# A graph kernel's f32 segment sums with the two matmul operands exchanged, and two small transposes added

## The diff under test

In `odd_rows` and `even_rows` the two operands change places. Before, W (125 x 125) or a weighted one-hot (128 x 125) was loaded as the weights and 64 columns of feature rows streamed; now the 64 columns of feature rows are the weights and the 125 columns stream. The sum comes out turned, 64 x 125; ScalarE copies it to a new SBUF tile `wide`, and one PE product with the identity turns it back to 125 x 64 in another part of the same PSUM bank, from where VectorE takes it as before.

```diff
+        wide = sb("wide", [D, 2, BN], F32)
...
 # VectorE, rows_stats
-                    e.wait_ge(ow_used, LR * (i + 1))
-                    mark(evr, e.scalar_tensor_tensor(Z[:, 0, :], PS[0:BN, 6, 0:D], ci[:, bass.ds(2 * i, 1)], at(XS, 2 * i),
+                    e.wait_ge(even_done, i + 1)
+                    mark(evr, e.scalar_tensor_tensor(Z[:, 0, :], PS[0:BN, 6, P:P + D], ci[:, bass.ds(2 * i, 1)], at(XS, 2 * i),
...
-                    mark(odr, e.scalar_tensor_tensor(Z[:, 1, :], PS[0:BN, 7, 320:320 + D], ci[:, bass.ds(2 * i + 1, 1)], at(XS, 2 * i + 1),
+                    mark(odr, e.scalar_tensor_tensor(Z[:, 1, :], PS[0:BN, 7, 448:448 + D], ci[:, bass.ds(2 * i + 1, 1)], at(XS, 2 * i + 1),
...
 # ScalarE
+            def even_out(i):
+                e.wait_ge(ow_used, LR * (i + 1))
+                need(e, even_done, i)
+                e.activation(wide[:, 0, :], PS[0:D, 6, 0:BN], ACT.Copy).then_inc(even_flat, 1)
+
+            def odd_out(i):
+                e.wait_ge(odd_summed, i + 1)
+                need(e, odd_done, i)
+                e.activation(wide[:, 1, :], PS[0:D, 7, 320:320 + BN], ACT.Copy).then_inc(odd_flat, 1)
...
                     if g == SPLIT and not first:
                         e.wait_ge(at_stored[1], 16 * i)
-                        e.wait_ge(odd_done, i)
+                        odd_out(i - 1)
                     counts_out(i, g)
+                    if g == 21:
+                        even_out(i)
...
 # PE, odd_rows
+                    need(e, odd_flat, i)
                 for h in range(h0, h1):
-                    ins = e.matmul(PS[0:BN, 7, 320:320 + D], W[0:BN, h, :], Y[:, h, :], start=h == 0, stop=h == NB - 1)
+                    ins = e.matmul(PS[0:D, 7, 320:320 + BN], Y[:, h, :], W[0:BN, h, :], start=h == 0, stop=h == NB - 1)
...
+            def odd_turned(i):
+                e.wait_ge(odd_flat, i + 1)
+                need(e, odd_taken, i)
+                e.matmul(PS[0:BN, 7, 448:448 + D], wide[:, 1, :], ident_f[0:D, 0:D], start=True, stop=True).then_inc(odd_done, 1)
+
+            def even_turned(i):
+                e.wait_ge(even_flat, i + 1)
+                need(e, even_taken, i)
+                e.matmul(PS[0:BN, 6, P:P + D], wide[:, 0, :], ident_f[0:D, 0:D], start=True, stop=True).then_inc(even_done, 1)
...
 # PE, even_rows
-                    ins = e.matmul(PS[0:BN, 6, 0:D], OHW[:, t, :], G[:, t, :], start=t == 0, stop=t == BT - 1)
+                    ins = e.matmul(PS[0:D, 6, 0:BN], G[:, t, :], OHW[:, t, :], start=t == 0, stop=t == BT - 1)
...
 # PE, build_turn
+                    if g == SPLIT + 1 and not first:
+                        odd_turned(i - 1)
...
+                    if g == 23:
+                        even_turned(i)
```

More of the change, by code:

```diff
@@ L294, in build @@
         key_made, key_tr, keys_out, kpf_used = sem("key_made"), sem("key_tr"), sem("keys_out"), sem("kpf_used")
-        odd_done, even_taken, odd_taken = sem("odd_done"), sem("even_taken"), sem("odd_taken")
+        odd_summed, odd_flat, odd_done, odd_taken = sem("odd_summed"), sem("odd_flat"), sem("odd_done"), sem("odd_taken")
+        even_flat, even_done, even_taken = sem("even_flat"), sem("even_done"), sem("even_taken")
         dot_ready = sem("dot_ready")
@@ L1134, in _ @@
             e.wait_ge(ow_used, LR * TURNS)
-            e.wait_ge(odd_done, TURNS)
+            e.wait_ge(odd_summed, TURNS)
             e.wait_ge(dot_ready, 2 * TURNS)
@@ L1328, in _ @@
                 turned_out(TURNS - 1, 1, n)
+            odd_out(TURNS - 1)
             deviation(TURNS - 1, 1)
@@ L1459, in odd_rows @@
                     e.wait_ge(w_out, DG * (i + 1))
+                    need(e, odd_flat, i)
                 for h in range(h0, h1):
-                    ins = e.matmul(PS[0:BN, 7, 320:320 + D], W[0:BN, h, :], Y[:, h, :], start=h == 0, stop=h == NB - 1)
+                    ins = e.matmul(PS[0:D, 7, 320:320 + BN], Y[:, h, :], W[0:BN, h, :], start=h == 0, stop=h == NB - 1)
                 if h1 == NB:
-                    ins.then_inc(odd_done, 1)
+                    ins.then_inc(odd_summed, 1)
+            def odd_turned(i):
[6 more added lines that the diff above has]
+                e.matmul(PS[0:BN, 6, P:P + D], wide[:, 0, :], ident_f[0:D, 0:D], start=True, stop=True).then_inc(even_done, 1)
             def even_rows(i, r):
                 if r == 0:
-                    need(e, even_taken, i)
+                    need(e, even_flat, i)
                 e.wait_ge(rows_in[r], 16 * tiles_of(r) * (i + 1))
@@ L1506, in _ @@
                 odd_rows(TURNS - 1, NB * n // NTB, NB * (n + 1) // NTB)
+            odd_turned(TURNS - 1)
             e.wait_ge(tr_out, 2 * NTB * TURNS)
```

## The program it belongs to

```python
def _L0_gnn_ref(weight, ps_w, review_feat, cj, ci, src, dst):
    feat = weight * cj
    pa = jax.nn.sigmoid(review_feat @ ps_w.T)
    msg = pa * feat[src]
    h = jax.ops.segment_sum(msg, dst, num_segments=weight.shape[0])
    return h * ci
...
x = _layernorm(x + _L0_gnn_ref(x, ps_w, edge_attr_64, node_vec1, node_vec1_n2, src, dst), axis=-1)
```

## Baseline

| | us |
|---|---|
| median of 3 runs | 2412.21 (2407.16 to 2447.64) |
| profiled execution, its own time | 2427.41 |
| its span | 2425.8 |
| PE matmul busy | 2056.0 (85%) |
| PE weight load busy | 1734.6 (72%) |
| VectorE busy | 1587.7 (65%) |
| ScalarE busy | 1035.3 (43%) |
| POOL busy | 1060.5 (44%) |

### One profiled run, no edit

How to read it: one execution, slowest core, us unless ns; L and a number is a source line. 1 busy time by engine, 2 the same in 40 slices (tenths; PEclk the granted TensorE clock), 3 DMA queues, 4 the chain that set the end, 5 groups by cost and what they waited for, 6 DMA issues and landing times.

```text
span 2425.8 us, 58263 instructions
## 1 busy us (share of the span) xinstructions
PE 2056.0 (85%) x19090; PEld 1734.6 (72%) x19090; DVE 1587.7 (65%) x4597; ACT 1035.3 (43%) x2106; POOL 1060.5 (44%) x946
## 2 busy tenths in 40 slices
PE   1049778999999777899998887989999999999898
PEld 1048767888888777888888787885555555899555
DVE  6688899888888899988888888731123310143323
ACT  0036676666666677666666575640111100010111
POOL 4646777666666777766666666500000000000011
PEclk9996888666666899766668686669999999999999
DMA  4423444333333334333334242329888798877785
GB/s 115 113 47 117 127 122 135 111 111 112 112 111 110 116 114 133 113 112 112 111 112 137 87 136 87 92 85 337 271 271 271 247 306 287 272 240 212 249 282 150
DMA packets 235424, 387.22 MB, mean 160 GB/s; under 512 B 63091, under 2 KB 172170, under 8 KB 228585
## 3 DMA queue, kind: packets, MB, share of 16 engines
q1 hardware_dynamic: 202918, 352.42, 44.9%
q0 software_dynamic: 32448, 34.04, 6.9%
HBM read 299.84 MB, written 86.43 MB: 159 GB/s over the span
## 4 chain that ended last, share of the span: by engine, by line
PE 63%; DVE 19%; issue 8%; ACT 4%; DMA 2%; POOL 2%; DVEq 1%; SPq 0%; ACTq 0%; POOLq 0%
PE PS L1602 22%; PE PS L1461 14%; PE PS L1452 6%; PE PS L1473 6%; PE PS L1439 6%; PE PS L1442 4%; DVE OHW L652 3%; PE PS L1599 3%; DVE KWH L636 3%; DVE KOH L626 2%; DVE LOH L626 2%; PE PS L1547 2%; ACT pairs L1281 1%; DVE ea L589 1%; POOL G L896 1%
## 5 line engine op out<-in xcount | busy, mean ns | idle before, releaser
L896 POOL DMA_INDIRECT G<-y_dram,srcc x850 | 949.9, 1118 | 446.8 <-issue 280.2
L1252 ACT ACTIVATE pairs<-PS 128x500 fp8e4<-128x500 f32 (+1 forms) x650 | 396.6, 619 | 490.0 <-PE PS L1442 247.6
L1602 PE MATMUL PS<-ring,XB 125*128 125x500 fp8e4 (+1 forms) x2600 | 558.6, 370 | 2.3 <-DMA ring<-at_dram 2.3
L1439 PE MATMUL PS<-KOH,LOH 128*128 128x100 f16 x3125 | 443.7, 246 | 119.5 <-DVE KWH L636 71.9
L1461 PE MATMUL PS<-Y,W 125*125 125x64 f32 x2500 | 475.6, 363 | 0.0
L1461 PEld LDWEIGHTS PS<-Y,W 125*125 125x125 f32 x2500 | 455.0, 279 | 0.0
L1602 PEld LDWEIGHTS PS<-ring,XB 125*128 125x128 f16 x2600 | 255.9, 99 | 257.2 <-issue 9.3
L1439 PEld LDWEIGHTS PS<-KOH,LOH 128*128 128x128 f16 x3125 | 325.5, 128 | 146.1 <-issue 83.8
L984 POOL DMA_DIRECT2D out<-OUTS x12 | 15.9, 1324 | 833.0 <-DVE OUTS L851 778.2
L1281 ACT ACTIVATE pairs<-PS 125x1024 fp8e4<-125x1024 f32 (+1 forms) x350 | 327.1, 935 | 38.9 <-PE PS L1452 38.0
L1452 PE MATMUL PS<-ident_b,pairs 128*128 128x128 bf16 x2500 | 259.6, 261 | 96.1 <-ACT pairs L1281 93.6
(11 more groups left out here) (215 smaller groups left out, 1608.4 us busy)
## 6 DMA issues: line engine op xcount, KB each, us to landing
ring<-at_dram SPq DMA_DIRECT2D x240, 640.0 KB, 4.7
ea<-edge_attr SPq DMA_DIRECT2D x52, 1088.0 KB
at_dram<-pairs SPq DMA_DIRECT2D x50, 800.0 KB
a_dram<-pairs SPq DMA_DIRECT2D x50, 768.0 KB
ring<-a_dram SPq DMA_DIRECT2D x60, 640.0 KB, 4.4
G<-y_dram,srcc POOLq DMA_INDIRECT x850
ring<-at_dram SPq DMA_DIRECT2D x20, 320.0 KB, 2.9
a_dram<-pairs SPq DMA_DIRECT2D x50, 32.0 KB
```

Source lines behind the costliest of these rows:

```text
L896: e.indirect_dma_start(out=to, out_offset=None, in_=table, in_offset=bass.IndirectOffsetOnAxis(ap=index, axis=axis)).then_inc(s, 16)
L1252: e.activation(to, frm, ACT.Copy, scale=CSC, saturate=False).then_inc(cnt_out, 1)
L1439: ins = e.matmul(PS[:, g % 2, at], LOH[:, t, :], KOH[:, t, :], start=True, stop=True)
L1602: ins = e.matmul(sums, XB[:, PLANE[p], h, 0:P], at_unit[0:BN, s, 0:n, k, 0:BN], start=h == 0, stop=h == NB - 1)
```

## On the chip

The kernel now needs 4.8% less time.

The kernel after took 2305.03 us (median of 4 runs, 2299.15 to 2307.58), the kernel before 2423.62 us in the same comparison (4 runs, 2407.16 to 2447.64): ratio 0.9519, 95% interval 0.9469 to 0.9568, faster by 4.8%. Where some executions of the kernel before lay more than 1.5% above its fastest, as beside the experiments, the ratio leaves these slow ones out, so it shows less gain than the two medians do. The profiled execution after took 2307.58 us by its own time, with a span of 2305.6 us, against 2425.8 us before.

A forecast was written before the change was run, and what follows sets the result against it. In the build, PE at half clock in the odd rows bounds some turns, VectorE the others at 54 us. Savings of 74 us over 24 turns and 8 us in the last odd rows: 2412 - 82 = 2330 us, range 2275 to 2405.

The forecast's parts named there:

- The bound: Build: PE at half clock sets some turns in the odd rows' f32 products; VectorE, 95% busy, sets the others, 54 us.
- The products: f32 products of odd and even rows: the exchange saves nothing in them, and costs at most some ns a record more.
- The clock: Odd rows: with 125 columns streamed the clock rises early and does not stay at half speed for their length.
- the turn: Build: 58.3 us a turn falls to 55.2, saving 24 x 3.1 = 74 us.
- the 1.2 us: Each build turn: allowance above VectorE's 54 us for low clock before the rise and the two small copies and turns.
- The second term: Last turn's odd rows, alone behind the build: of 19 us of PE on average some 8 should go.
- The other side: Clock independent of streamed columns; stream, copies and turns cost 1 to 2 us a turn: about 2445 us; slower by over 2%: 0.05.

## Looking back

### Why the prediction was right on the cause and short on the size

The measured time was 2305 us; forecast were 2330 us, with 2275 to 2405 as the range. The gain came nearly all from TensorE's clock: with 125 streamed columns instead of 64 in each f32 product of the odd rows, the mean granted clock of the build rose from 0.74 to 0.89, PE left the path, and a turn went from 58.2 to 54.0 us. The gain itself was missed by more than the time: 82 us were forecast and 119 measured (2423.62 to 2305.03). The forecast started from 2412 us, the median of three executions, 11 us under the one of the comparison, and that helped it by luck.

**The bound: right.** The prediction said that part of the turns were set by PE at half clock (1.2 GHz) in the odd rows' f32 products, and the others by VectorE at about 54 us a turn. Before the change the odd rows were 21.0% of the chain of waits through the build, the largest piece; after it 2.9%, and the turns took 54.0 us. With 48 of the 50 odd products of a turn left out as well they took 53.9, so PE's odd rows no longer set them. That VectorE does is read from its busy time, 95%, and from its one-hots' 37% of the chain; no run made its work shorter.

**The products: no cheaper, right.** The prediction said that the exchange saves nothing in the products at a given clock and may add a few ns. At half clock a record took 209 to 210 ns before and after, at full clock (2.4 GHz) it went from 110 to 118. The load record did shrink, from a median of 189 to 136 ns at full clock, but it lay beside the running products. The prediction's reason, that the 64-column stream hides behind the wide load, fits one side: 128 streamed columns beside 125 weight columns cost 113 ns. What sets the 110 to 118 ns stays open, for with 125 columns streamed the record took 118 ns with 64 weight columns and 115 with 128. The Trainium skill, "TensorE: Matmul & The Clock Gate", section "Step-by-step: what each phase is for", says that a load takes time by its column count and runs while the product before it streams. By that rule, narrower weights give a shorter load and no shorter product here, and the traces agree: with 128-column weights put back into the changed kernel it took 2302 us.

**The clock: right, and it is the main cause.** The prediction said that the clock would rise early in the odd rows once they stream 125 columns instead of 64. In one stretch entered at half clock it was full 5 us after the first odd-row product; in the kernel before it stayed at half through such a stretch, over 25 us with PE never idle. In the whole trace before, 16 stretches at half clock lasted 34 us or more; after, the longest lasts 14 us. The proof is the kernel before with each product's 64 columns streamed twice and nothing exchanged: 2300.7 us, the whole gain. In the odd rows of the kernel before PE was busy 10 us of 10 by the profile, at a clock of 0.50. The Trainium skill, "TensorE: Matmul & The Clock Gate", section "Part 1: The HAM clock gate (the "warmup" mystery)", says that the gate sets the clock by how busy PE has been of late. If that is read as the busy time of the profile, the odd rows of the kernel before would have run at full clock and the exchange would have had nothing to gain there; the trace shows otherwise, and the measurement decides.

**Where it acts: the odd rows.** With only the odd rows exchanged the kernel took 2299 us, with only the even rows 2414 us, no measurable difference to before. The even rows come later in the turn and mostly ran at full clock already: in the trace before, their records took 147 ns on average (249.2 us for 1700), those of the odd rows 190.

**The size: the term that was mis-sized is the turn.** The forecast took 58.3 us a turn before and 55.2 after, 54 of VectorE's floor and 1.2 for low clock before the rise and for the added copies and turns, and so 74 us for 24 turns. Measured were 58.2 before, 54.0 after and 102 us. The step that failed is the 1.2 us: short half-clock stretches were still there, and so were the copies and turns, but they cost nothing that shows, since they pass beside VectorE, 95% busy. With 48 of the 50 odd products of a turn left out, the mean clock of the build is back at 0.73 and the turns still take 53.9 us. Without the 1.2 us the same sum gives 24 x (58.3 - 54) = 103 us. The second term, 8 us for the last turn's odd rows, which were thought to stand alone behind the build, was measured as 8 us for them (23.8 to 15.6 us from the first to the last) and 8 more in the last turn ahead of them, 74.1 to 65.8 us from its key product on. They don't stand alone, though: with them nearly all left out, the time from the last key product to the passes was 87.4 us instead of 89.0, since ScalarE's copies of the counts fill their place. The passes, which the forecast left out, gave 2 us.

**The other side did not come.** A clock that does not depend on the streamed columns, with 1 to 2 us more a turn for the wider stream and the added copies and turns, was priced at 2445 us. The clock does depend on them, and the added work on PE is small: the 50 records of each of the two turns back took 14.3 and 10.7 us of PE time in all.

### What to carry to other kernels

Where PE is busy all the time, read the granted clock of that stretch before counting its instructions: here a stretch with no idle time ran at half clock for over 25 us, and its records cost 210 ns instead of 110. In an f32 product with some 125 weight columns and only 64 streamed ones, the stream could be made twice as long for 3 to 8 ns a record at full clock; exchanging the operands is one way, and streaming the same columns twice was as good here and needs no copy and no turning back. What such a gain is worth ends where the next engine sets the pace, here at about 54 us a turn, and slack beside that floor swallows both leftover half clock and small added work.

### What the runs showed of the hardware that was not expected

Streaming each product's 64 columns twice, the second time for nothing, made the kernel faster: four executions of 2297 to 2306 us, against seven of 2372 to 2462 us before (ratio 0.9617, 0.9503 to 0.9731). Doubling the streamed columns from 64 to 128 beside a 125-column f32 weight load left the record at full clock nearly as long: 14 records took 1.58 us in that kernel, 113 ns each, against 110.

The kernel before is also the less steady one. Among its own executions the time follows the mean granted clock of the whole execution: 2371.77 us at 0.866, for instance, 2409.10 us at 0.845 and 2434.42 us at 0.813. The five kernels in which the odd rows stream 125 or 128 columns, or are nearly gone, spread over 7 to 11 us in four runs each, the one with only the even rows exchanged over 13. What decides in which turns the kernel before falls into the long half-clock stretch was not tried.
